# Reordering the key, shift-row and expert-weight transfers of a two-layer decoder

## The edit

- In the gelu stage the weights of experts 4 and 5 are issued only once expert 0's second matmul is done, those of experts 6 and 7 once expert 2's is; before, all were issued at once.
- `first`, in the gelu stage, lays the `k_y` side of batch 0 alone. Batch 1's goes to the prologue of the last attention, behind its small loads.
- In the main part, batch 2's `k_y` side (`fourth`) comes behind unit 0's shift rows; batch 1's `k_x` side comes behind unit 1's. Before, both stood between the two sets of rows.
- GpSimd hides batch 2's keys at tile 3 instead of tile 9; the splitting of batch 3's keys starts at tile 4 and ends at tile 9.

```diff
@@ gelu_experts, block.sync
                 for k in range(PARTS):
                     e = slice(EP * k, EP * k + EP)
+                    if k >= 2:
+                        sp.wait_ge(y_ready, 2 * k - 3)
                     sp.dma_start(w1[:, e, :], d["L0_ffn_W1"][:, e, :]).then_inc(w1_in[k], 16)
@@ KeyLoads
-        for b in range(2):
-            sp.wait_ge(self.keys.hid_done, b + 1)
-            sp.wait_ge(self.keys.k_done, NKC * (b + 1))
-            self.load_y(sp, b)
+        sp.wait_ge(self.keys.hid_done, 1)
+        sp.wait_ge(self.keys.k_done, NKC)
+        self.load_y(sp, 0)
 
     def second(self, sp):
         self.load_x(sp, 0)
 
     def third(self, sp):
+        self.load_y(sp, 1)
+
+    def fourth(self, sp):
         sp.wait_ge(self.keys.k_alone, 4 * NKC)
         sp.wait_ge(self.keys.hid_alone, 1)
         self.load_y(sp, 2)
@@ cross1, prologue, block.sync
                     sp.dma_start(wo[:, :, :], d["wo_rows"]).then_inc(tail_in, 16)
+                    laid.third(sp)
@@ cross1
-        SPLITS = {0: (0, 6), 1: (6, 10), **{m: (2 * m + 6, 2 * m + 8) for m in range(2, 9)}}
+        SPLITS = {0: (0, 6), 1: (6, 10), 2: (10, 12), **{m: (2 * m + 4, 2 * m + 6) for m in range(4, 10)}}
@@ cross1, main part, block.sync
                     shift_to_rows(n)
 
                     if n == 0:
+                        laid.fourth(sp)
+                    elif n == 1:
                         sp.wait_ge(keys.k_alone, 4 * (B * NKC - keys.ALONE))
                         load_k_x(sp, 1)
-                        laid.third(sp)
                     elif n == 3:
@@ cross1, main part, block.gpsimd
-                    if m == 8:
+                    if m == 3:
+                        keys.hide_alone(pool, 2)
+                    elif m == 9:
                         pool.wait_ge(keys.k_alone, 4 * (B * NKC - keys.ALONE))
                         laid.end_x(pool, 1)
-                    elif m in (9, 10):
-                        keys.hide_alone(pool, m - 7)
+                        keys.hide_alone(pool, 3)
```

## The program it belongs to

```python
x = x + _L0_ffn_ref(...)    # h = gelu(x@W1+b1); y = h@W2+b2; top-2 gates
x = x + _L1_attn_ref(...)   # the gru stage
# _L1_xattn_ref, 32 heads of 4 features, 56 queries, 1500 keys per sequence
scores = jnp.einsum('bqhd,bkhd->bhqk', qp, kp) / np.sqrt(dh).astype(qp.dtype)
mask = key_padding_mask[:, None, None, :] | attn_mask[None, None, :, :]
scores = jnp.where(mask, NEG, scores)
attn = jax.nn.softmax(scores, axis=-1)
y = jnp.einsum('bhqk,bkhd->bqhd', attn, vp)
```

## Baseline

| what | value |
|---|---|
| time, median of 3 runs (lowest to highest) | 509.95 us (509.64 to 511.65) |
| the profiled execution: its own time | 515.94 us |
| its span on the slowest core (all cores) | 514.2 us (503.7 to 514.2) |
| granted TensorE clock, mean by core | 0.915 to 0.961 |
| TensorE (PE) busy | 468.9 us, 91% |
| VectorE (DVE) busy | 325.7 us, 63% |
| ScalarE (ACT) busy | 245.0 us, 48% |
| GpSimd (POOL) busy | 154.2 us, 30% |
| moved by the SyncE queue | 32.44 MB |

### Its profile

The page is one execution under the profiler, slowest core; times in us unless marked ns, Lnnn a source line. Parts: engine busy times, 40 slices in busy tenths (PEclk is TensorE's granted clock), DMA queues, the critical chain, the costliest instruction groups (busy, mean ns, idle before and its releaser), DMA issues. The chain is left out here.

```text
span 514.2 us, 9133 instructions; the slowest of 8 cores (503.7 to 514.2 us)
## 1 busy us (share of the span) xinstructions
PE 468.9 (91%) x3106; PEld 313.2 (61%) x3106; DVE 325.7 (63%) x748; ACT 245.0 (48%) x478; POOL 154.2 (30%) x277
## 2 busy tenths in 40 slices
PE   9699979999999799698499967999999999997996
PEld 8366566999998689697386322434344443333875
DVE  5678829999997265234797644667787777511442
ACT  4899531443444366152851422356746544563321
POOL 1174303886786223012480800011111111110100
PEclk9899999999999998767578876889999999999899
DMA  6930013332000195660000270000550130000800
GB/s 142 316 94 1 0 57 109 111 104 75 3 1 1 38 291 110 139 163 16 0 3 0 72 153 9 0 2 1 114 120 3 39 84 2 2 1 2 242 5 9
DMA packets 21240, 33.86 MB, mean 66 GB/s; under 512 B 5417, under 2 KB 13150, under 8 KB 21194
## 3 DMA queue, kind: packets, MB, share of 16 engines
q1 hardware_dynamic: 20794, 32.44, 24.1%
q0 software_dynamic: 400, 0.84, 0.7%
HBM read 20.50 MB, written 0.11 MB: 40 GB/s over the span
## 5 line engine op out<-in xcount | busy, mean ns | idle before, releaser
L1973 ACT ACTIVATE cross_p<-cross_s_ps 125x896 f32<-125x896 f32 x96 | 88.1, 917 | 107.7 <-PE cross_s_ps L1892 107.7
L2026 DVE TENSOR_TENSOR cross_top<-cross_a_ps,cross_top 125x448 f32<-125x448 f32 x158 | 91.1, 617 | 49.4 <-PE cross_a_ps L1848 49.0
L1509 POOL TENSOR_TENSOR cross_ring<-cross_ring,cross_shift 125x224 f32<-125x224 f32 x87 | 63.8, 769 | 28.7 <-ACT cross_shift L1483 16.7
L1995 POOL COPY cross_v<-all_v 125x64 f32<-125x64 f32 x96 | 22.7, 237 | 160.2 <-PE cross_o_ps L1911 160.1
L1892 PE MATMUL cross_s_ps<-cross_s_y,keys_k_y 128*128 128x448 bf16 x192 | 55.3, 372 | 6.9 <-DMA cross_s_y<-cross_row 6.9
L1911 PE MATMUL cross_o_ps<-cross_p,cross_v 125*20 125x224 f32 x768 | 57.9, 375 | 0.7 <-ACT cross_p L1973 0.7
L1451 PE MATMUL cross_o_ps<-cross_ctx_n,cross_ring 125*112 125x129 f32 x384 | 57.1, 276 | 0.7 <-ACT cross_ring L1494 0.7
L1892 PE MATMUL cross_s_ps<-cross_s_x,all_k_both 128*128 128x448 bf16 x192 | 55.8, 374 | 0.0
L1451 PEld LDWEIGHTS cross_o_ps<-cross_ctx_n,cross_ring 125*112 125x112 f32 x384 | 52.2, 176 | 3.7 <-ACT cross_ring L1494 1.4
L1848 PE MATMUL cross_a_ps<-cross_s_y,keys_k_y 128*128 128x448 bf16 x174 | 52.0, 383 | 1.9 <-DVE cross_s_y L2009 1.9
L1416 PE MATMUL cross_s_ps<-cross_q,context_ctx_t 128*125 128x224 f32 x192 | 51.5, 358 | 1.5 <-PEq L31 1.5
(11 more groups left out here) (346 smaller groups left out, 765.4 us busy)
## 6 DMA issues: line engine op xcount, KB each, us to landing
experts_w<-in_L_ffn_W SPq DMA_DIRECT2D x8, 512.0 KB, 6.8
cross_ctx_n<-in_ctx_n SPq DMA_DIRECT2D x4, 750.0 KB
all_k_both<-keys_k_hi SPq DMA_DIRECT2D x32, 93.8 KB
all_k_both<-keys_k_mid SPq DMA_DIRECT2D x32, 93.8 KB
cross_mask<-in_mask SPq DMA_DIRECT2D x4, 656.2 KB
keys_k_y<-all_hidden SPq DMA_DIRECT2D x4, 656.2 KB
context_ctx_t<-in_ctx_t SPq DMA_DIRECT2D x3, 750.0 KB, 8.8
experts_gu<-in_L_ffn_gate_up_w SPq DMA_DIRECT2D x4, 512.0 KB
```

The source lines that it names most:

```text
L1509: nc.gpsimd.tensor_tensor(ring[:, m % RING, :], ring[:, m % RING, :], shift[m // KT % 2][:, :], ALU.add).then_inc(shifted_p, 1)
L1973: nc.scalar.activation(p[m % NP][:, :, :], s_ps[0:KP, GU * (m % 2):GU * (m % 2) + GU, 0:GQ], ACT.Exp)\
L1995: nc.gpsimd.tensor_copy(v_1[:, m % NV, :, 0:DH], keys.v[:, n // 2, t, first:first + HU * DH] .rearrange("p (h c) -> p h c", h=HU)).then_in ...
L2026: nc.vector.tensor_tensor(top[n % 2][:, k, :], bank, top[n % 2][:, k, :], ALU.max)\
```

## Timing with the edit

The kernel now needs 3.3% less time.

The changed kernel takes 494.42 us (median of 4 runs) against 510.8 us for the kernel before (median of 4 runs). The ratio is 0.9666, with a 95% interval of 0.9616 to 0.9715, so the change saves 3.3%, about 16.4 us, where 9 us were forecast.

The account below looks back on a forecast made before the run. TensorE, busy 91% of the span, was taken to set the time, its idle stretches being winnable. 510.0 - 6.9 - 1.3 - 2.6 + 1.2 = 500.4, plus 0.6 for a lower clock, gave 501.0 us; range 497.0 to 505.5.

Parts of the forecast that it names:

- all three places: Second set of shift rows, end of the gelu experts, prologue of the last attention: claimed -6.9 and -1.3, -2.6, +1.2 us.
- The wait for shift rows: Last attention's main part: TensorE's 6.9 us wait for the second set of shift rows was claimed to go.
- the slow clock behind it: Behind the shift-row wait: the 1.2 GHz stretch of matmuls was claimed to go, about 1.3 us more.
- The end of the gelu stage: Without batch 1's key loads, the stage after the gelu experts was claimed to start near 216.1 us, 2.6 us gained.
- Held weights: Gelu experts: weights issued later for experts 4 and 6 were claimed to cost nothing if they land before needed.
- The prologue's end slips: Prologue: taking in the moved key loads was claimed to delay its end by 0.3 to 2.5 us, say 1.2.
- 0.6 us on top for a lower clock: Whole kernel: 0.6 us added for a lower granted clock once the idle time is gone.
- The sum: Whole kernel: 510.0 - 6.9 - 1.3 - 2.6 + 1.2 = 500.4 us, before the 0.6 on top.
- The reverse way out: Held weights 3 us late at each of two experts, prologue slipping 4, clock falling further: 513 us; slower given 0.03.

## Afterwards

### Why the prediction was wrong

The forecast was 501.0 us, with a range of 497.0 to 505.5; measured were 494.4. The direction and all three places were right, the sizes of the two gains were not.

- **The wait for shift rows, counted as 6.9 us and 1.3 us for the slow clock behind it: mis-sized, and the main miss.** The main cause of the measured gain is that this wait is gone: with the new order of the shift rows alone, the last attention's main part fell from 217.6 to 205.1 us and the kernel took 496.7 to 500.8 us instead of 509.2 to 511.9. That is 12.5 us in the main part, about 10 of wait and, as the rest, 2.5 behind it. The 6.9 us were read on core 1, the slowest of the profile, which was granted a clock of 0.81 in its dense work from 194 to 350 us, while cores 2 to 5 were granted 1.00 there. The end of the wait is set by GpSimd, whose splitting has to be over, and by SyncE, which then had some 20 us of issues (16 for x keys, 9 for y keys) to get through; neither follows that clock. Its start is set by TensorE, which comes 4.1 us earlier at full clock. The same profile showed 9.6 to 11.1 us on cores 2 to 5. The prediction quoted 6.7 to 9.9 us for other cores, overlooked the 11.1 of core 2, and drew nothing from the range. The forecast's size does fit the cores it was read from: on cores at 0.81, a kernel with the new order of the rows took 217.0 to 218.6 us for the main part against 224.6 to 225.2 before, some 7 us less.
- **The end of the gelu stage, counted as 2.6 us: mis-sized for the same reason.** It gave 4.9 us. VectorE, waiting on TensorE, was done 2.6 us ahead of SyncE on core 1 and 4.7 us ahead of it on a core at full clock (212.6 against 217.3), and that lead is what the shorter queue gives back. The later key loads are the cause: with the weights issued all at once and only those loads kept away the stage took 35.4 us, with the loads back in it and no hold 40.1.
- **Held weights "cost nothing if they land".** In the changed kernel they landed in time on all cores, and with the later loads gone the hold costs about 0.1 us (35.6 against 35.4 for the stage). As a statement of the hold by itself it fails: alone on the kernel before it cost 1% (515.3 us against 509.2 to 511.9), not through late weights, but because SyncE's later issues in the same program order slid behind them and ended the stage.
- **The prologue's end slips by 0.3 to 2.5 us, say 1.2.** The idle time at its end grew by 1.1 us on core 1, and the prologue as a whole is 1.5 us longer (14.3 against 12.8). Right.
- **0.6 us on top for a lower clock.** The clock did not fall but rose: from 251 to 455 us the cores had a mean granted clock of 0.99 after, against 0.95 to 0.97 on cores 2 to 5 before, as there is one stop less for it to fall in.
- **The sum.** It subtracted waits of an execution at 515.94 us from a median of 509.95. In the one, four cores were granted 0.81; the other goes with cores at full clock, and the difference of 6 us was the sign of it. With what was measured afterwards against cores 2 to 5, the same sum is 510.0 - 10.1 - 2.5 - 4.9 + 1.5 = 494.0; the 10.1 and most of the 4.9 could be read from those cores beforehand, the 2.5 is a remainder.
- **The reverse way out**, late weights and a prologue longer by 4 us, did not come about at that size: in the eight profiles TensorE waited for held weights on one core alone, 0.7 and 0.5 us for expert 6's with batch 1's x keys put ahead of the rows again (for expert 0's, which are not held, up to 2.4 us), and the prologue took 13.9 to 14.5 us wherever it had the loads.

An intermediate theory of this study also fell: that the higher mean clock after the change (0.962 to 0.976 against 0.915 to 0.961) was an effect of the held weights and part of the gain. With the hold alone taken out, the changed kernel took 493.2 to 494.2 us at full clock, and another kernel with the hold had four cores at 0.81. What puts cores at 0.81 in one execution and not in the next was not settled, nor whether the hold makes it rarer.

### What to carry to other kernels

Before a wait is turned into a gain, look whether the core it is read from runs at the clock of the timed runs: a wait whose start follows TensorE and whose end follows a chain of DMA issues is shorter on a slow core, and so under-prices its removal. Count the issues that an in-order queue has to get through between a small urgent transfer being ready and being issued (here 0.63 us each for the x keys, about 1 us for the y keys), and put the urgent one first. A transfer held back is a hold on everything behind it in that queue, which costs next to nothing only while the queue ends its stage about when the compute engines do (here 0.3 us behind VectorE, at a cost of some 0.1 us).

### What the runs showed of the hardware

- A third level of the granted clock, 0.81, lies between full and half (0.50 in the window of 218 to 222 us on core 1). In the profile before it held in dense work on cores 0, 1, 6 and 7 from about 194 to 350 us, with TensorE busy for 9.3 of 10 us ahead of it (184 to 194 us on core 1) and for 10.0 of 10 at its end and behind it; in the kernel with both bulk loads behind the rows it held on cores 2 to 5. In these two profiles it came in pairs of neighbouring cores and crossed the dies (cores 0 to 3 and 4 to 7). The Trainium skill, page "TensorE: Matmul & The Clock Gate", section "Part 1: The HAM clock gate", describes a peak-current limiter that takes a whole die to 13/16 of the clock (0.8125) while dense matmuls last on three of its cores. The level agrees with the 0.81 of the rows; that it takes the whole die does not agree with this profile, as cores 2 and 3 of the first die stood at 1.00 beside cores 0 and 1 at 0.81; and here it ended at about 350 us while the matmuls went on.
- The three shift rows let the waiting matmul start 3.1 to 3.2 us after the first of them was issued, whether one or two bulk loads of 1.4 to 1.5 MB stood ahead of them in the queue.
- Behind waits of about 2.3 us the clock fell on some cores (0.83 in the window of 290 to 300 us on core 1 with the x keys in between, wait 2.25 us) and not on others (1.00 on cores 0 and 7, waits 2.41 and 2.27 us).
